# Target attention on eight cores: three short branches into later parts of the tensor engine's loop, and a new order of the last products

## The chip, the cores and the metric

The kernel runs on one Trainium2 chip, as the same program on 8 NeuronCores. Each core takes an eighth of the batch and exchanges nothing with the others. A core has TensorE (PE: matmuls, and its weight loads), VectorE (DVE), ScalarE (ACT), GpSimd (POOL) and a sync engine (SP), which here only issues DMAs and waits. Each engine runs its own list of instructions in order; semaphores order them among each other. The metric is the device time in microseconds of the slowest core.

## The reference

```
q = target_item @ W_q.T                      # (2048, 128) -> 4 heads of 32
k = history_sequence @ W_k.T                 # (2048, 200, 128)
v = history_sequence @ W_v.T
scores = einsum('bhd,bhld->bhl', q, k) / sqrt(32)
scores = where(mask != 0, scores, -inf)
attn = softmax(scores, axis=-1)
out = einsum('bhl,bhld->bhd', attn, v)
return out.reshape(B, 128) @ W_o.T           # (2048, 128)
```

All of it is float32. The history is 200 rows of 128 numbers for each of 2048 batch items, 26.2 MB for a core, and is the only large input. The kernel never makes k or v: W_k is folded into the query (u = q W_k for each head) and W_v into the output projection, so that the history itself is used twice, once transposed against u (the scores) and once as it lies against the attention weights (the context).

## The kernel before

**Tiling.** A core has 256 batch items, in 8 groups of 32. A group's history fills one of four buffers `x`, 13 steps wide (12 of 512 columns and a last one of 256), and comes in several DMA loads: three loads for most groups (steps 0 to 4, 4 to 8, 8 to 13), six for groups 2 and 6, seven for group 7. A unit is a group, but for the last group, which is two units, A1 (steps 0 to 6) and B1 (steps 6 to 13).

**The stages of a unit.** DVE transposes each load into `xT` (L295, `transpose_rows`). PE makes `ps_scores` from `xT` and `keys` on top of a product that adds the mask (`scores`, L517 to L554, in two pieces). DVE takes the maximum (L299). ACT takes the exponential (L413). DVE transposes the probabilities (L308). ACT and POOL, and in unit B1 DVE too, copy them into `weights` (L207, 16 copies in all). PE multiplies `weights` by the history (`weighted`, L556 to L589, in two halves). ACT scales the context (L433), PE transposes it (`transpose_ctx`, L591), ACT copies it into `ctxT` (L438). `project` multiplies it by the folded output weights, for groups 0 to 3 and then for 4 to 7.

**The set-up.** PE waits for the constants (L608, L609), transposes the targets, makes the folded weights and u (L611 to L628), runs six products on zeros (`keep_busy`, L632) and enters the loop. ACT places `keys` from the transposed u.

**The loop.** PE alone has a loop (L643), of two turns. A turn holds the work of units 0, 1 and 2 (second turn: 4, 5 and 6), with parts for one turn only behind a branch: the first block (L650 to L653, units 3's products) is jumped over in the first turn, and the last block (L662 to L674, unit 3's scores and unit 2's products) in the second. After it the last stretch follows as written, from `scores(A1, 0)` to `project(1)`. The other engines' lists have no loop.

**What orders the work.** The order is written out by hand in each engine's list. SP issues the loads of groups 0 to 2 at once, group 3's after `scores_ready` 1 and `early_keys_ready` (L240 to L242), and group g's, from group 4 on, when the context products of group g - 4 are done (L245). DVE takes the loads in turn, and its list stands before each maximum until PE has finished that unit's scores: it takes the maximum of unit u - 1 after the first loads of unit u, so a late `scores` holds back every later transposition.

In the last stretch PE has `weighted(A1, 0)`, then the transposition of group 6's context, then `weighted(B1, 0)`, then the transposition of group 7's context and the projection. ACT has before: its share of the copies of B1, `normalize_ctx(6)`, `copy_ctxT(6)`, then the scaling of unit A1's part of group 7 (`ctx_part`).

Of the kernel before, what the change touches and what calls it, by code (L numbers as in the profile page):

```python
# [34 lines left out]
def target_attention(nc, consts, hist, mask, y):  # L35
# [19 lines left out]
    WHOLE = GROUPS - 1  # L55
# [3 lines left out]
    A1, B1 = range(NU - 2, NU)  # L59
# [14 lines left out]
    COPIES = [(tile, a) for tile in range(TILES) for a in range(A)]  # L74

    def act_copies(u):
        return COPIES[0:6] if u >= B1 else COPIES[0:9]

    def dve_copies(u):
        return COPIES[6:12] if u >= B1 else []  # L80

    def pool_copies(u):
        return COPIES[12:16] if u >= B1 else COPIES[9:16]

    PROJECTED = [(0, 4), (4, GROUPS)]

# [1 line left out]
    with ctx:  # L88
# [108 lines left out]
        def ctx_bank(u):  # L197
            return ps_ctx[u % 4][:, 0:D]
# [207 lines left out]
        def _(act):  # L406
# [20 lines left out]
            def normalize_ctx(g):  # L427
                act.wait_ge(ctx_ready, g + 1)
                act.wait_ge(inverse_ready, g + 1)
                if g >= 2:  # L430

                    act.wait_ge(ctxT_ready, g - 1)
                nc.scalar.activation(ctx_rows[g % 2][:], ctx_bank(g), ACT.Copy,  # L433
                                     scale=inverse[:, g:g + 1]).then_inc(ctx_by_act, 1)

            def copy_ctxT(g):
                act.wait_ge(ctxT_ready, g + 1)
                nc.scalar.copy(ctxT[:, :, GROUP * g:GROUP * (g + 1)].rearrange("p h (n i) -> p h n i", i=PAIR),  # L438
                               ps_trans[:, 0:P].rearrange("p (n h i) -> p h n i", h=H, i=PAIR)).then_inc(ctxT_copied, 1)

            def copy_y(n):
                rows = GROUP * (PROJECTED[n][1] - PROJECTED[n][0])
                act.wait_ge(y_ready, n + 1)
                nc.scalar.copy(y_out[0:rows, n], y_bank[n][0:rows, 0:D]).then_inc(y_copied, 1)
# [54 lines left out]
                                 scale=-1.0).then_inc(rescale_ready, 1)  # L499
            spread_weights(B1)  # L500
            normalize_ctx(WHOLE - 1)
            copy_ctxT(WHOLE - 1)
            act.wait_ge(ctx_ready, A1 + 1)
            act.wait_ge(factor_ready, 1)
            nc.scalar.activation(ctx_part[:], ctx_bank(A1), ACT.Copy, scale=factor[:, 0:1]).then_inc(part_scaled, 1)
            copy_ctxT(LAST)
            copy_y(1)

# [2 lines left out]
        def _(pe):  # L511
# [79 lines left out]
            def transpose_ctx(g):  # L591
                if g == LAST:
                    pe.wait_ge(ctx_by_dve, 1)
                else:
                    pe.wait_ge(ctx_by_act, g + 3 if g < 2 else g - 1)
                pe.wait_ge(ctxT_copied, g + 3 if g < 2 else g - 1)
                nc.tensor.transpose(ps_trans[:, 0:P], ctx_rows[g % 2][:], ident[:]).then_inc(ctxT_ready, 1)  # L597

            def project(n):
# [5 lines left out]
                                            start=(h == 0), stop=(h == H - 1))  # L605
                last.then_inc(y_ready, 1)

            pe.wait_ge(ident_ready, 1)  # L608
            pe.wait_ge(const_loaded, 16)  # L609
            for c in range(CHUNKS):  # L610
# [16 lines left out]
                                        tile_position=(HD * h, 0))  # L627
            last.then_inc(out_product_ready, 1)  # L628
            pe.wait_ge(zeros_ready, 1)

            pe.wait_ge(uT_ready, 1)
            keep_busy(6, ps_y[:])  # L632
            pe.wait_ge(picks_ready, PAIR)
# [9 lines left out]
            with pe.Fori(0, 2):  # L643
                for u in range(LOOPED - 1):
                    scores(u, 0)
                    if u == 2:
                        weighted(u - 1, 0)
                    scores(u, 1)
                    if u == 0:
                        with pe.If_ne(turn, 0):  # L650
                            weighted(LOOPED - 1, 0)
                            transpose_ctx(LOOPED - 2)
                            weighted(LOOPED - 1, 1)  # L653
                    if u == 1:
                        weighted(u - 1, 0)
                        with pe.If_ne(turn, 0):
                            transpose_ctx(LOOPED - 1)
                        weighted(u - 1, 1)
                    if u == 2:
                        transpose_ctx(u - 2)  # L660
                        weighted(u - 1, 1)
                with pe.If_eq(turn, 0):  # L662
                    scores(LOOPED - 1, 0)
                    scores(LOOPED - 1, 1)
                    weighted(LOOPED - 2, 0)
                    transpose_ctx(LOOPED - 3)
                    weighted(LOOPED - 2, 1)
                    pe.sem_inc(keys_ready, -LOOPED)
                    pe.sem_inc(masked_ready, -1)
                    pe.sem_inc(xT_ready, -transposed_until(LOOPED, 0))  # L670
                    pe.sem_inc(weights_by_act, -LOOPED)
                    pe.sem_inc(weights_by_pool, -LOOPED)
                    pe.sem_inc(ctx_by_act, -LOOPED)
                    pe.sem_inc(ctxT_copied, -LOOPED)  # L674
                pe.reg_alu(turn, turn, 1, ALU.add)
# [5 lines left out]
            scores(B1, 1)  # L681
            weighted(WHOLE - 1, 1)
            weighted(A1, 0)
            transpose_ctx(WHOLE - 1)
            weighted(B1, 0)
            transpose_ctx(LAST)
            project(1)

# [36 lines left out]
```

## Time and profile before

| | |
|---|---|
| Time, median of 3 runs | 105.48 us (105.36 to 105.77) |
| The profiled execution's own time | 105.8 us |
| Its slowest core's span (core 6) | 104.2 us |
| Spans of cores 0 to 7 | 102.5, 103.3, 103.9, 103.8, 102.5, 104.1, 104.2, 101.7 us |
| Mean granted TensorE clock, cores 0 to 7 | 0.90, 0.90, 0.91, 0.91, 0.95, 0.89, 0.92, 0.94 |
| Busy on core 6: PE / DVE / ACT / POOL | 75.2 / 74.2 / 44.9 / 26.3 us |
| Bytes moved by DMA on core 6 | 27.13 MB, a mean of 260 GB/s over the span |

Busy time is summed over the span and tells little by itself. What matters is what an engine waited for: a timeline row ends, in brackets, with the idle time before the instruction and what released it. "issue" there means that the profile shows nothing that the engine waited for: neither a semaphore nor data. The queue "q8 instruction" brings TensorE's instructions, and "q1" the data.

### The profile page before, as it was taken

Reading aid. Unit: us, or ns where it says so; the run is one execution under the profiler, and the core shown is the slowest. Engines: PE = TensorE matmul, PEld = TensorE weight load, DVE = VectorE, ACT = ScalarE, POOL = GpSimd, SP = SyncE. Lnnn points to the kernel's source line nnn. Section 1 sums busy time; section 2 is a strip of 40 time slices with the busy share of each in tenths; the row PEclk is TensorE's granted clock in tenths of the full one; section 3 lists DMA queues with packets and bytes.
Section 4 is the critical chain, followed back from the end, with each engine's and each line's share of the span. In section 5 each row is a group of like instructions: output and inputs, shape, how many; then the busy total and the mean of one; then the engine's idle time right before and its main releaser. Section 6 shows DMA issues by size and latency. Waiting matters only on the chain.

```text
span 104.2 us, 3789 instructions; the slowest of 8 cores (101.7 to 104.2 us)
## 1 busy us (share of the span) xinstructions
PE 75.2 (72%) x1534; PEld 51.8 (50%) x1534; DVE 74.2 (71%) x86; ACT 44.9 (43%) x161; POOL 26.3 (25%) x82
## 2 busy tenths in 40 slices
PE   0259574930499985972970599999899998799741
PEld 0133221520147953851760374884886976697630
DVE  3706896699595996699798296199999999627210
ACT  2240179502760295027821806028349028688311
POOL 5602996000600070006001600007015007133000
PEclk9999999995555999999999556999999999999999
DMA  0969999999999999999999999999999970100000
GB/s 6 309 208 302 317 333 319 296 342 344 342 352 303 315 341 357 332 308 324 362 309 326 353 326 334 294 338 343 307 342 307 348 293 13 29 3 6 6 0 25
DMA packets 5485, 27.13 MB, mean 260 GB/s; under 512 B 608, under 2 KB 992, under 8 KB 3552
## 3 DMA queue, kind: packets, MB, share of 16 engines
q1 hardware_dynamic: 5472, 26.95, 79.0%
q8 instruction: 9, 0.15, 0.6%
q14 instruction: 4, 0.03, 0.1%
HBM read 26.81 MB, written 0.13 MB: 259 GB/s over the span
## 4 chain that ended last, share of the span: by engine, by line
PE 39%; DMA 20%; issue 19%; DVE 13%; ACT 4%; SPq 2%; DVEq 0%; ACTq 0%
DMA x<-hist 20%; PE ps_scores L541 17%; PE ps_ctx L576 13%; DVE xT L295 10%; PE ps_scores L549 4%; ACT weights L207 3%; DVE probsT L308 2%; PE ps_trans L597 1%; PE ps_ctx L583 1%; PE ps_ctx L604 1%; PE ps_scores L530 1%; SPq L230 1%; DVE negmax L299 1%; SPq L234 0%; ACT probs L413 0%
## 5 line engine op out<-in xcount | busy, mean ns | idle before, releaser
L295 DVE STREAM_TRANSPOSE xT<-x 128x1024 f32<-128x1024 f32 (+5 forms) x34 | 57.8, 1725 | 11.6 <-DMA x<-hist 11.5
L207 POOL COPY weights<-probsT 32x104 f32<-32x104 f32 (+2 forms) x60 | 15.7, 262 | 63.0 <-DVE probsT L308 49.2
L576 PE MATMUL ps_ctx<-x,weights 128*32 128x128 f32 x768 | 26.1, 284 | 6.6 <-issue 5.7
L541 PE MATMUL ps_scores<-xT,keys 128*32 128x128 f32 (+4 forms) x544 | 27.1, 346 | 3.4 <-issue 1.8
L207 ACT COPY weights<-probsT 32x104 f32<-32x104 f32 (+2 forms) x78 | 20.8, 267 | 13.1 <-DVE probsT L308 10.3
L576 PEld LDWEIGHTS ps_ctx<-x,weights 128*32 128x32 f32 x768 | 21.4, 113 | 4.3 <-issue 3.4
L541 PEld LDWEIGHTS ps_scores<-xT,keys 128*32 128x32 f32 x544 | 17.1, 118 | 12.3 <-issue 8.9
L413 ACT ACTIVATE probs<-ps_scores,negmax 128x416 f32<-128x416 f32 (+2 forms) x9 | 5.1, 571 | 24.3 <-DVE negmax L299 24.3
L299 DVE TENSOR_REDUCE negmax<-ps_scores 128x1 f32<-128x417 f32 (+2 forms) x9 | 4.7, 526 | 7.6 <-PE ps_scores L549 7.6
L530 PE MATMUL ps_scores<-masked,picks 128*128 128x416 bf16 (+2 forms) x9 | 3.3, 362 | 7.3 <-issue 6.0
L308 DVE STREAM_TRANSPOSE probsT<-probs 128x416 f32<-128x416 f32 (+2 forms) x9 | 4.8, 531 | 1.4 <-ACT probs L413 1.4
L453 ACT COPY keys<-x 32x128 f32<-32x128 f32 x16 | 4.8, 302 | 2.3 <-DVE x L319 2.1
L530 PEld LDWEIGHTS ps_scores<-masked,picks 128*128 128x128 bf16 x9 | 0.9, 104 | 9.5 <-issue 9.5
L549 PE MATMUL ps_scores<-xT,keys 128*64 128x32 f32 x128 | 5.4, 229 | 0.0
L549 PEld LDWEIGHTS ps_scores<-xT,keys 128*64 128x64 f32 x128 | 4.5, 142 | 1.6 <-issue 1.6
L597 PEld LDWEIGHTS ps_trans<-ident,ctx_rows 128*128 128x128 f32 x8 | 1.1, 144 | 7.6 <-issue 7.5
L453 ACT COPY keys<-uT 32x128 f32<-32x128 f32 x16 | 4.8, 300 | 0.2
L433 ACT ACTIVATE ctx_rows<-ps_ctx,inverse 128x128 f32<-128x128 f32 x7 | 2.6, 368 | 3.4 <-PE ps_ctx L583 3.3
L611 PE MATMUL ps_trans<-ident,x 128*128 128x128 f32 x2 | 0.7, 434 | 4.6 <-DMA x<-consts 4.6
L438 ACT COPY ctxT<-ps_trans 128x128 f32<-128x128 f32 x8 | 2.1, 261 | 4.1 <-PE ps_trans L597 4.1
L583 PE MATMUL ps_ctx<-x,weights 128*64 128x128 f32 x32 | 3.8, 317 | 0.0
L597 PE MATMUL ps_trans<-ident,ctx_rows 128*128 128x128 f32 x8 | 2.7, 339 | 1.4 <-DVE ctx_rows L401 0.8
(61 smaller groups left out, 45.9 us busy)
## 6 DMA issues: line engine op xcount, KB each, us to landing
x<-hist SPq DMA_DIRECT2D x10, 1024.0 KB, 16.8
x<-hist SPq DMA_DIRECT2D x15, 512.0 KB, 10.5
x<-hist SPq DMA_DIRECT2D x5, 1152.0 KB, 21.1
x<-hist SPq DMA_DIRECT2D x2, 640.0 KB, 19.1
x<-consts SPq DMA_DIRECT2D x1, 384.0 KB, 3.4
x<-hist SPq DMA_DIRECT2D x1, 384.0 KB, 12.9
x<-hist SPq DMA_DIRECT2D x1, 256.0 KB, 12.7
mask_in<-mask SPq DMA_DIRECT2D x1, 200.0 KB, 7.5
```

The lines of the kernel that those rows point to most:

```text
L207: last = engine_copy(weights[g % 2][QUAD * a:QUAD * (a + 1), t0:t1, tile, a, :], probsT[g % 2][QUAD * tile:QUAD * (tile + 1), t0:t1, a, :])
L295: nc.vector.transpose(xT[g % 2][:, c0:c1], x[k][:, c0:c1]).then_inc(xT_ready, 1)
L299: nc.vector.reduce_max(negmax[:, u:u + 1], ps_scores[u % 2][:, score_columns(u).start:S + 1], AX.X, negate=True).then_inc(negmax_ready, 1)
L308: nc.vector.transpose(probsT[g % 2][:, t0:t1].rearrange("p t a m -> p (t a m)"), probs[g % 2][:, t0:t1].rearrange("p t j -> p (t j)")).the ...
L413: nc.scalar.activation(probs[g % 2][:, t0:t1].rearrange("p t j -> p (t j)"), ps_scores[u % 2][:, score_columns(u)], ACT.Exp, bias=negmax[: ...
L453: last = nc.scalar.copy(keys[rows, :, n0:n0 + TILES, a].rearrange("p b n h i -> p b h n i"), uT[c][rows].rearrange("p (b h n i) -> p b h n ...
L530: nc.tensor.matmul(ps_scores[u % 2][:, cols], picks[:, n0:n0 + TILES].rearrange("p n a h b -> p (n a h b)"), masked[:, t0:t1].rearrange("p ...
L541: last = nc.tensor.matmul(ps_scores[u % 2][QUAD * tile:QUAD * (tile + 1), first:first + (full - s0) * QUAD], keys[:, b, n0 + tile].rearran ...
L549: last = nc.tensor.matmul(ps_scores[u % 2][64 * pair:64 * (pair + 1), S - QUAD:S], keys[:, b, n0 + 2 * pair:n0 + 2 * pair + 2].rearrange(" ...
L576: op = nc.tensor.matmul(ctx_bank(u)[QUAD * tile:QUAD * (tile + 1), :], held[:, t, tile].rearrange("p a m -> p (a m)"), x[g % XBUFS][:, at: ...
L583: op = nc.tensor.matmul(ctx_bank(u)[64 * pair:64 * (pair + 1), :], held[:, FULL, 2 * pair:2 * pair + 2].rearrange("p s a m -> p (s a m)"), ...
L597: nc.tensor.transpose(ps_trans[:, 0:P], ctx_rows[g % 2][:], ident[:]).then_inc(ctxT_ready, 1)
```

## The change

It has three parts.

1. On PE, a `visit` is an unconditional branch to a small block (`pad`) that stands in the middle of the loop's code and holds one register move and a branch back. The code around a pad jumps over it with one branch. Two visits (`second_group`, `third_group`) stand at the very start of the PE list, and a third (`fourth_group`) after the set-up's last products. The pads stand ahead of `weighted(0, 0)` of the loop, ahead of `weighted(1, 1)`, and ahead of `weighted(2, 1)` in the block for the first turn only.
2. In the last stretch PE makes `weighted(B1, 0)` before the transposition of group 6's context and no longer after it; ACT scales `ctx_part` before it copies group 6's context and no longer after it.
3. Of B1's 16 weight copies ACT makes 5 for 6, DVE 6 as before, and POOL 5 for 4.

```diff
     def act_copies(u):
-        return COPIES[0:6] if u >= B1 else COPIES[0:9]
+        return COPIES[0:5] if u >= B1 else COPIES[0:9]
 
     def dve_copies(u):
-        return COPIES[6:12] if u >= B1 else []
+        return COPIES[5:11] if u >= B1 else []
 
     def pool_copies(u):
-        return COPIES[12:16] if u >= B1 else COPIES[9:16]
+        return COPIES[11:16] if u >= B1 else COPIES[9:16]
...
             spread_weights(B1)
             normalize_ctx(WHOLE - 1)
-            copy_ctxT(WHOLE - 1)
             act.wait_ge(ctx_ready, A1 + 1)
             act.wait_ge(factor_ready, 1)
             nc.scalar.activation(ctx_part[:], ctx_bank(A1), ACT.Copy, scale=factor[:, 0:1]).then_inc(part_scaled, 1)
+            copy_ctxT(WHOLE - 1)
             copy_ctxT(LAST)
             copy_y(1)
...
+            visited = pe.alloc_register("visited")
+
+            def visit(name):
+
+                nc.br(f"{name}_pad", engines=[mybir.EngineType.PE])
+                nc.switch_bb(f"{name}_home")
+
+            def pad(name):
+                nc.br(f"{name}_past", engines=[mybir.EngineType.PE])
+                with nc.body(f"{name}_pad", valid_engines=[mybir.EngineType.PE]):
+                    pe.reg_mov(visited, 1)
+                    nc.br(f"{name}_home", engines=[mybir.EngineType.PE])
+                nc.switch_bb(f"{name}_past")
+
+            visit("second_group")
+            visit("third_group")
             pe.wait_ge(ident_ready, 1)
             pe.wait_ge(const_loaded, 16)
...
             pe.wait_ge(zeros_ready, 1)
-
+            visit("fourth_group")
             pe.wait_ge(uT_ready, 1)
             keep_busy(6, ps_y[:])
...
                     if u == 1:
+                        pad("second_group")
                         weighted(u - 1, 0)
...
                     if u == 2:
                         transpose_ctx(u - 2)
+                        pad("third_group")
                         weighted(u - 1, 1)
                 with pe.If_eq(turn, 0):
                     scores(LOOPED - 1, 0)
                     scores(LOOPED - 1, 1)
                     weighted(LOOPED - 2, 0)
                     transpose_ctx(LOOPED - 3)
+                    pad("fourth_group")
                     weighted(LOOPED - 2, 1)
...
             weighted(A1, 0)
+            weighted(B1, 0)
             transpose_ctx(WHOLE - 1)
-            weighted(B1, 0)
             transpose_ctx(LAST)
             project(1)
```

PE's list at its start, where the set-up begins (`ps_trans` takes the transposed targets, `ps_ctx` the first folded weights):

```order
-L611 MATMUL ps_trans<-ident,x 128x128 x2
-L615 MATMUL ps_ctx<-x 128x128 x4
-L620 MATMUL ps_y<-x,tgtT 128x512
-L620 MATMUL ps_scores<-x,tgtT 128x512
-L622 MATMUL ps_trans<-ident,x 128x128
-L626 MATMUL ps_ctx<-x 128x128 x4
+L612 UNCONDITIONAL_BRANCH x2
+L627 MATMUL ps_trans<-ident,x 128x128 x2
+L631 MATMUL ps_ctx<-x 128x128 x4
+L636 MATMUL ps_y<-x,tgtT 128x512
+L636 MATMUL ps_scores<-x,tgtT 128x512
+L638 MATMUL ps_trans<-ident,x 128x128
```

Two branches now stand ahead of the first transposition; the products are the same, 16 lines further down in the file. The third branch stands between the last of these products and the six on zeros.

PE's list at its end, from the second half of group 6's products (`ps_trans` takes a transposed context, the last row is the projection), first as it was:

```order
L576 MATMUL ps_ctx<-x,weights 32x128 x24
L583 MATMUL ps_ctx<-x,weights 64x128 x2
L576 MATMUL ps_ctx<-x,weights 32x128 x24
L597 MATMUL ps_trans<-ident,ctx_rows 128x128
L576 MATMUL ps_ctx<-x,weights 32x128 x24
L583 MATMUL ps_ctx<-x,weights 64x128 x2
L597 MATMUL ps_trans<-ident,ctx_rows 128x128
L604 MATMUL ps_ctx<-outW,ctxT 128x128 x4
```

and the same place as it is now:

```order
L576 MATMUL ps_ctx<-x,weights 32x128 x24
L583 MATMUL ps_ctx<-x,weights 64x128 x2
L576 MATMUL ps_ctx<-x,weights 32x128 x48
L583 MATMUL ps_ctx<-x,weights 64x128 x2
L597 MATMUL ps_trans<-ident,ctx_rows 128x128 x2
L604 MATMUL ps_ctx<-outW,ctxT 128x128 x4
```

The 24 products of A1 and the 24 of B1 now stand in a row, and both transpositions behind them.

ACT's list at its end (`weights` are the copies of B1, `ctx_part` the scaled part of unit A1):

```order
-L207 COPY weights<-probsT 32x7x8 x6
+L207 COPY weights<-probsT 32x7x8 x5
 L433 ACTIVATE ctx_rows<-ps_ctx,inverse 128x128
-L438 COPY ctxT<-ps_trans 128x4x32
-L505 ACTIVATE ctx_part<-ps_ctx,factor 128x128
-L438 COPY ctxT<-ps_trans 128x4x32
+L504 ACTIVATE ctx_part<-ps_ctx,factor 128x128
+L438 COPY ctxT<-ps_trans 128x4x32 x2
```

One copy is gone, and the scaling stands ahead of both copies of transposed contexts.

## Rows read from the trace of the kernel before

**Rows 1.** The cores: span in us, granted TensorE clock.

```profile
core 0: 102.5 us, clock 0.897
...
core 2: 103.9 us, clock 0.914
...
core 6: 104.2 us, clock 0.918
```

**Rows 2.** The page, core 6: DMA share of 40 slices in tenths; instruction packets.

```profile
DMA  0969999999999999999999999999999970100000
...
q8 instruction: 9, 0.15, 0.6%
```

**Rows 3.** Timeline, PE, core 6: start, us, line, tile, [idle before <-releaser].

```profile
27.44 0.50 PE L530 MATMUL ps_scores<-masked,picks 128*128 128x416 bf16 x1 [5.74 <-issue]
...
41.65 0.75 PE L576 MATMUL ps_ctx<-x,weights 128*32 128x128 f32 x19 [1.23 <-issue]
...
49.19 2.80 PE L541 MATMUL ps_scores<-xT,keys 128*32 128x256 f32 x63 [1.77 <-issue]
...
58.51 0.37 PE L576 MATMUL ps_ctx<-x,weights 128*32 128x128 f32 x1 [4.48 <-issue]
```

**Rows 4.** Timeline, PE, core 0: the shortest first stall of the eight cores.

```profile
27.25 0.51 PE L530 MATMUL ps_scores<-masked,picks 128*128 128x416 bf16 x1 [2.98 <-issue]
```

**Rows 5.** DMA queues, core 6, 60 to 88 us: packets, MB, share.

```profile
q8 instruction: 1, 0.02, 0.2%
```

**Rows 6.** Waits of PE, core 6, 59 to 88 us: total, times, longest.

```profile
PE ps_scores L541 <- DVE xT L295: 0.4, 1, 0.4
PE ps_scores L530 <- issue: 0.2, 1, 0.2
```

**Rows 7.** Timeline, DVE, core 6: maxima of units 0 and 4, load 2 of group 7.

```profile
22.92 0.55 DVE L299 TENSOR_REDUCE negmax<-ps_scores 128x1 f32<-128x417 f32 x1
...
67.26 0.59 DVE L299 TENSOR_REDUCE negmax<-ps_scores 128x1 f32<-128x417 f32 x1 [3.16 <-PE ps_scores L549]
...
84.12 1.23 DVE L295 STREAM_TRANSPOSE xT<-x 128x1024 f32<-128x1024 f32 x1
```

**Rows 8.** Timeline, DVE, cores 2 and 0: the same load of group 7.

```profile
83.76 1.25 DVE L295 STREAM_TRANSPOSE xT<-x 128x1024 f32<-128x1024 f32 x1 [0.46 <-DMA x<-hist]
...
82.40 1.25 DVE L295 STREAM_TRANSPOSE xT<-x 128x1024 f32<-128x1024 f32 x1 [0.46 <-DMA x<-hist]
```

**Rows 9.** Waits of DVE, core 6, 22.92 to 67.27 us.

```profile
DVE xT L295 <- DMA x<-hist: 6.6, 7, 2.4
DVE negmax L299 <- PE ps_scores L549: 5.4, 3, 3.2
```

**Rows 10.** Timeline, PE, core 6: the set-up.

```profile
4.64 0.66 PE L611 MATMUL ps_trans<-ident,x 128*128 128x128 f32 x2 [4.64 <-DMA x<-consts]
...
11.63 0.81 PE L626 MATMUL ps_ctx<-x 32*128 32x128 f32 x8 [0.50 <-ACT x L470]
13.60 2.72 PE L515 MATMUL ps_y<-zeros 128*128 128x512 bf16 x6 [1.16 <-DVE x L319]
17.67 0.34 PE L530 MATMUL ps_scores<-masked,picks 128*128 128x416 bf16 x1 [1.35 <-ACT keys L453]
```

**Rows 11.** Timeline, all engines, core 6: the last stretch.

```profile
94.83 1.52 PE L576 MATMUL ps_ctx<-x,weights 128*32 128x128 f32 x48
94.83 1.48 ACT L207 COPY weights<-probsT 32x56 f32<-32x56 f32 x6 [0.42 <-DVE probsT L308]
94.85 1.32 DVE L207 COPY weights<-probsT 32x56 f32<-32x56 f32 x6
94.88 1.05 POOL L207 COPY weights<-probsT 32x56 f32<-32x56 f32 x4 [2.52 <-DVE probsT L308]
...
96.96 0.30 PE L597 MATMUL ps_trans<-ident,ctx_rows 128*128 128x128 f32 x1 [0.61 <-ACT ctx_rows L433]
...
97.30 1.52 PE L576 MATMUL ps_ctx<-x,weights 128*32 128x128 f32 x48
...
99.38 0.35 DVE L401 SCALAR_TENSOR_TENSOR ctx_rows<-ps_ctx,factor,ctx_part 128x128 f32<-128x128 f32 x1 [2.14 <-PE ps_ctx L583]
...
99.99 0.30 PE L597 MATMUL ps_trans<-ident,ctx_rows 128*128 128x128 f32 x1 [0.80 <-DVE ctx_rows L401]
```

## Prediction, made before the changed kernel ran

> **What bounds the kernel now.** I read the cores first, then the page's slices, then PE's timeline, then DVE's timeline on several cores, and last the final stretch on all engines.
>
> The cores differ by 2.5 us, and the slowest, core 6, has 104.2 us, 0.3 more than core 2 [rows 1]. The time is that of the slowest, so what one core gains counts only down to the next. The slices of the DMA stand at nine tenths from the fourth to the 32nd, that is to about 83 us [rows 2]. The data stream is full for nearly the whole kernel, and a wait of PE in the middle takes nothing from it as long as loads are issued in time.
>
> PE's timeline has four stalls with the releaser "issue" in the loop's first turn, 5.74, 1.23, 1.77 and 4.48 us, 13.2 in all [rows 3]. Two things say that these are its own instructions arriving late. They stand at even distances. After the second stall 22 of its half's 48 matmul records are still to come (the 19 of its row and three behind the next tile's first); the third has one record of unit 3's scores behind it, the fourth all but one of its half. By the code that makes 22 + 32 + 16 + 1 + 48 + 4 + 1 + 1 = 125 records from the second to the third, and 63 + 16 + 47 = 126 to the fourth, each with its weight load, so some 250 instructions. And nine instruction packets of 0.15 MB together arrive in the span [rows 2], but only one of them between 60 and 88 us, in which all of the second turn lies [rows 5], where PE waits 0.2 us for "issue" [rows 6]. So code comes in blocks of some 250 instructions, one behind the other while the data stream is full, and what has come stays at least for the second turn.
>
> Which wait ends last? DVE at 67.26 us waits 3.16 us for the scores of unit 4, which the stall of 4.48 us held up; from there it runs without a wait to load 2 of group 7 at 84.12 [rows 7]. On cores 2 and 0 the same load is waited for from DMA, at 83.76 and 82.40 [rows 8]. From that start to the span's end it is 103.9 - 83.76 = 20.1 us, 102.5 - 82.40 = 20.1 and, on core 6, 104.2 - 84.12 = 20.1 [rows 1, 7, 8]. So the end is the start of that transposition plus 20.1 us on every one of them: on core 2 and 0 the data stream sets it, and on core 6 lateness of DVE, which goes back to PE's stalls.
>
> **The visits: what they take away.** They bring three of the late blocks while nothing waits. With a block that is there, the stalls 5.74 and 4.48 go, and with the blocks between, which then need only follow in order, 1.23 and 1.77. I count the pads to lie in the 250 instructions that start just ahead of the first stall's target, at the second and at the fourth stall; the last is the nearest call, as its pad stands only one matmul and a transposition behind the place of the fourth stall. What is late next is the data: core 6 can fall from 84.12 to where the load lands, which its own rows don't show and which cores 0 and 2 put at 82.4 to 83.76. As the slowest core counts, and core 2 has nothing late to give back, I take 83.76: a gain of 0.36 us. The bound on the other side is 82.40, a gain of 1.72.
>
> **The visits: what they cost.** The loaded price of a block is a stall of 2.98 [rows 4] to 5.74 us [rows 3], plus up to 0.6 for the branch that began before the last matmul ended; I take 5.7. The first visit begins about 1.1 us in, when no load runs yet; no row has an idle fetch, so from 0.5 (nothing to wait for but the transfer) to 5.7, and I take 2.5. The second meets the first loads: 5.7. PE then waits until 1.1 + 2.5 + 5.7 = 9.3 us, against 4.64 now [rows 10]: 4.7 us late, because the constants hide only the rest. The third visit begins when the products of the set-up end, 12.44 + 4.7 = 17.1 us, and lasts to 22.8. The waits for u (1.16) and keys (1.35) are then over [rows 10]. The six zero products take 2.72, scores of unit 0 some 3.7 at the full clock and up to 5.7 at half of it, as the first piece doubles: they end at 29.2 to 31.3 us instead of 21.7. The first maximum, T0, is then at about 31.4 and no longer at 22.92 [rows 7].
>
> Queued behind that maximum on DVE are all further transpositions. Between the maxima of units 0 and 4 DVE waited 6.6 + 5.4 = 12.0 us [rows 9], so 67.26 - 22.92 - 12.0 = 32.3 us is work; from the maximum of unit 4 to load 2 of group 7 it is 84.12 - 67.26 = 16.9 us without a wait [rows 7]. Load 2 of group 7 can thus not start before T0 + 49.2. With T0 = 31.4 that is 80.6, less than 83.76: the whole lateness is absorbed. It stops being absorbed at T0 = 34.6, and eats the other gains at T0 = 35.9 (below). Behind the third visit stand group 3's loads as well (SP waits for unit 0's scores): eight groups in some 80 us from the third on [rows 2] put the end of group 2's data at about 33 us by even shares, so at 31.4 the stream just stays full. The branches over the pads, five in the loop, cost a few hundredths each; nothing to less than 0.3 us, hidden by DVE.
>
> The Trainium skill speaks against this part. "Runtime: NRT & Kernel Launch", section "Instruction fetch mechanics", says that fetch is purely sequential, that there are only two lines, and that a taken branch out of that window forces a fetch; by it a visited block would be gone again when the loop reaches it, and the change would come out as the second rival below. The same section and "Advanced Engine Details and Errata", "ISA Cache", give TensorE 128 KB in lines of 256 instructions, eight by my division, and rows 5 and 6 agree with that and not with two, since the loop's seven blocks stay for the second turn.
>
> **The last products.** B1's products start at 97.30, after A1's (94.83 + 1.52 = 96.35), a wait for the scaled context and the transposition at 96.96 [rows 11]. In the new order they need A1's end, 96.35, and the copies: ACT 94.83 + 1.48 - 0.25 = 96.06, DVE 94.85 + 1.32 = 96.17, POOL 94.88 + 1.05 + 0.26 = 96.19 [rows 11]. So they start at 96.35, 0.95 us earlier. Then DVE's last scaling starts at 98.43 for 99.38, and needs `ctx_part`, which ACT can make from about 97.3 on, when DVE's factors are there. The price is behind: the transposition of group 6 and its copy on ACT now stand ahead of group 7's transposition. It starts at about 98.2, takes 0.30, its copy some 0.4 to about 98.9, and group 7's transposition is due at 99.99 - 0.95 = 99.04. That just fits. The gain is 0.95, with 0.6 at the other end if the copy comes last, and I take 0.95. This stretch is alike on all cores.
>
> **Sum.** 84.12 falls to 83.76 (0.36), the tail 20.1 to 19.15 (0.95): a span of 102.9 us. The profiled execution has 1.6 us around its span (105.8 - 104.2), which gives 104.5; it lies 0.3 above the median 105.48, so 104.2 us for a median.
>
> **Rivals.**
> - *The visits are dear (slower).* The block behind a visited one is fetched as well, ahead of the next one asked for, so that the second visit waits for two. For it: in the loop each block is asked for ahead. Against it: a second packet in the same queue may follow the first at once. Another 5.7 us makes T0 37.1, load 2 of group 7 starts at 86.3, the span is 86.3 + 19.15 = 105.4 and the time 106.7. It decides from T0 = 35.9, where 85.1 + 19.15 is 104.2 again; and from about 33 on group 3's loads come late for the stream, which adds to it.
> - *The visited blocks are not kept.* Then the early cost stays and the stalls stay: scores of unit 1 at 31.4 + 5.7 = 37.1 instead of 27.44, 9.7 us late, of which PE's own slack in the first turn takes 1 and the tail 0.95: 113 us. Rows 5 and 6 speak against it for blocks reached in order; for one reached by a branch no row does.
> - *Half absorbed.* T0 between 34.6 and 35.9: the tail's gain is left in part, 104.2 to 105.5, centre 104.9.
> - *The tail gives nothing.* The copy of group 6 holds up group 7's transposition by what was gained; then 105.1.
>
> **Chances.** Forecast 0.57, half absorbed 0.13, dear visits 0.15, not kept 0.08, tail without gain 0.07. The measurement tells apart about 0.5%, 0.53 us: faster is below 104.95, slower above 106.0. Faster: 0.55 + 0.08 = 0.63. Slower: 0.13 + 0.07 = 0.20. Same: the rest, 0.17. The forecast's own range is 102.9 (all cores at 82.40) to 104.9; the whole range 103.0 to 106.7 leaves out the case of blocks not kept and some of the dear visits.
>
> **What would show it.** The four issue stalls gone from PE's first turn, and three or more instruction packets in the first 25 us; PE's first transposition near 9 us and a hole of some 5.7 us ahead of the zero products; the maximum of unit 0 near 31 us; DVE waiting for DMA, not for scores, at load 2 of group 7 on most cores; from there to the end 19.15 us, with A1's and B1's products in a row. I am wrong if DVE reaches that load late on all cores, if any stall above 1 us is left at the fourth place, or if the tail stays at 20.1 us.

## The result, and the profile after

The changed kernel takes 113.38 us (median of 4 runs, 112.92 to 114.19) against 105.42 us of the kernel before, measured beside it: a ratio of 1.079, interval 1.071 to 1.087. It is 8 us slower, far outside the forecast range, and close to what the prediction gave the rival of blocks that are not kept, 113 us. For the third visit alone (e4 below) no ratio is given, since three of its four runs fell into the chip's slower state: 109.55 us is the median of all four, and the fast one took 107.61.

The slowest core of the profiled execution is core 2, 111.3 us. First its instruction packets, from the page (queue, packets, MB, share):

```profile
q8 instruction: 16, 0.26, 1.1%
```

Sixteen for nine before [rows 2]: seven blocks were fetched for nothing. PE's timeline of that core shows both halves of the loss (start, us, line, tile, idle before and its releaser):

```profile
15.36 0.66 PE L627 MATMUL ps_trans<-ident,x 128*128 128x128 f32 x2 [15.36 <-issue]
...
30.17 2.72 PE L515 MATMUL ps_y<-zeros 128*128 128x512 bf16 x6 [7.01 <-issue]
...
39.57 0.34 PE L530 MATMUL ps_scores<-masked,picks 128*128 128x416 bf16 x1 [2.59 <-issue]
...
47.71 1.99 PE L576 MATMUL ps_ctx<-x,weights 128*32 128x128 f32 x62 [1.19 <-issue]
...
61.39 0.37 PE L583 MATMUL ps_ctx<-x,weights 128*64 128x128 f32 x1 [3.39 <-issue]
...
71.45 0.34 PE L530 MATMUL ps_scores<-masked,picks 128*128 128x416 bf16 x1 [1.08 <-issue]
```

The first two rows are the visits: the set-up begins at 15.36 us for 4.64 [rows 10], and a hole of 7.0 us stands ahead of the zero products. The others are stalls for code, as in [rows 3], although each of these blocks had been visited or stood behind a visited one: 2.59 us at unit 1's scores, and by the count of records (some 120 to a block) one at each of the next three blocks, 1.19, 0.68 (not shown) and 3.39. At the fourth stall's place of [rows 3] core 2 has none; the other cores have up to 1.2 us there. The 1.08 us in the last row stands at the start of the second turn, where the kernel before had 0.25 on core 6; e9 below, which fetches nothing in its loop, has it too. The branches themselves, all three visits in one row of PE's sequencer (min, median and max in ns):

```profile
L612 PEldq COMPARE_BRANCH  x3: 4607/7202/8395, 1.2 to 22.5; - x3
```

In order of time they took 4.6, 8.4 and 7.2 us. What this does to DVE, and through it to the loads, is in DVE's timeline:

```profile
37.10 0.59 DVE L299 TENSOR_REDUCE negmax<-ps_scores 128x1 f32<-128x417 f32 x1 [8.58 <-PE ps_scores L549]
...
66.97 0.59 DVE L299 TENSOR_REDUCE negmax<-ps_scores 128x1 f32<-128x417 f32 x1 [2.90 <-PE ps_scores L549]
...
75.23 0.59 DVE L299 TENSOR_REDUCE negmax<-ps_scores 128x1 f32<-128x417 f32 x1
...
92.09 1.23 DVE L295 STREAM_TRANSPOSE xT<-x 128x1024 f32<-128x1024 f32 x1
```

The first, the third and the fourth answer to [rows 7]; the second is the maximum of unit 3, which waited 2.90 us for scores that the stall of 3.39 us had held up. The maximum of unit 0 comes at 37.10 for 22.92, that of unit 4 at 75.23 for 67.26, and load 2 of group 7 is transposed at 92.09 for 84.12, without waiting for data. So of the 14.2 us that are lost at the first maximum 8.0 are left at the fifth, and they stay to the end. SP waits for unit 0's scores before it issues group 3, 21.7 us in all, and in the window 30 to 45 us the stream runs dry (busy tenths and GB/s, 40 slices of 0.375 us):

```profile
DMA  8999999999957743212100509689959979929919
GB/s 262 350 360 415 404 369 401 358 341 322 295 197 292 309 180 139 101 49 98 55 27 27 66 0 197 197 284 437 262 218 437 306 240 350 328 44 240 262 66 393
```

From about 35 us it falls, and from 36 to 39 us little moves. From load 2 of group 7 to the end it is 111.3 - 92.09 = 19.2 us, for 20.1 before.

### The profile page after: what moved, and what is told of

Read it like the earlier page. It is cut to its first block, busy times and chain, and to the rows that moved or that the text cites. A ratio compares the mean times of both kernels' runs of the same rounds, so it can differ in the third digit from the quotient of the medians.

```text
span 111.3 us, 3803 instructions; the slowest of 8 cores (105.2 to 111.3 us)
## 1 busy us (share of the span) xinstructions
PE 73.4 (66%) x1534; PEld 50.6 (45%) x1534; DVE 73.7 (66%) x86; ACT 44.6 (40%) x160; POOL 26.6 (24%) x83
## 4 chain that ended last, share of the span: by engine, by line
PE 47%; issue 28%; DVE 14%; DMA 5%; ACT 3%; DVEq 0%; ACTq 0%
PE ps_scores L541 18%; PE ps_ctx L576 15%; DVE xT L295 12%; DMA x<-consts 5%; PE ps_scores L549 4%; PE ps_y L515 2%; PE ps_ctx L583 2%; PE ps_y L636 2%; ACT weights L207 2%; PE ps_scores L530 1%; PE ps_trans L597 1%; DVE probsT L308 1%; PE ps_ctx L604 1%; PE ps_ctx L631 1%; DVE uT L319 1%
## 5 line engine op out<-in xcount | busy, mean ns | idle before, releaser
L295 DVE STREAM_TRANSPOSE xT<-x 128x1024 f32<-128x1024 f32 (+5 forms) x34 | 57.2, 1717 | 4.2 <-DMA x<-hist 4.2
L576 PE MATMUL ps_ctx<-x,weights 128*32 128x128 f32 x768 | 24.8, 274 | 2.8 <-issue 1.9
L576 PEld LDWEIGHTS ps_ctx<-x,weights 128*32 128x32 f32 x768 | 20.4, 110 | 5.1 <-issue 4.1
L515 PE MATMUL ps_y<-zeros 128*128 128x512 bf16 x6 | 2.7, 623 | 7.0 <-issue 7.0
L319 DVE STREAM_TRANSPOSE x<-ps_y 128x512 f32<-128x512 f32 x1 | 0.7, 716 | 7.0 <-PE ps_y L636 7.0
```

The costliest lines, as they stand in the source:

```text
L295: nc.vector.transpose(xT[g % 2][:, c0:c1], x[k][:, c0:c1]).then_inc(xT_ready, 1)
L515: nc.tensor.matmul(spare, zeros[:, 0:P], zeros[:, 0:spare.shape[1]], start=True, stop=True)
L576: op = nc.tensor.matmul(ctx_bank(u)[QUAD * tile:QUAD * (tile + 1), :], held[:, t, tile].rearrange("p a m -> p (a m)"), x[g % XBUFS][:, at: ...
```

## The experiments

In what follows, "block" is a stretch of some 250 instructions that arrives as one packet. Blocks 0 and 1 are there at the start (the kernel before fetches its first block just ahead of unit 1's scores); the pads lie in blocks 2, 4 and 6. All ratios are to the kernel before, measured beside the run. "In order" and "leaps" are explained with e8 and e9.

| run | visited | packets | maximum of unit 0 | time, median | ratio and interval |
|---|---|---|---|---|---|
| before | none | 9 | 22.9 | 105.42 | |
| the change | 2, 4, 6 | 16 | 37.1 | 113.38 | 1.079 (1.071 to 1.087) |
| e1 | none, new tail | 9 | | 104.67 | 0.991 (0.987 to 0.995) |
| e2 | 2, 4, 6 | 16 | 37.6 | 114.61 | 1.085 (1.079 to 1.091) |
| e3 | 2 | 9 | 23.4 | 105.23 | 0.996 (0.993 to 0.999) |
| e4 | 6 | 11 | 27.8 | 109.55 | |
| e5 | 2, 4 | 13 | 29.5 | 108.56 | 1.029 (1.021 to 1.037) |
| e6 | 4 | 11 | 23.6 | 104.37 | 0.989 (0.980 to 0.998) |
| e12, e6 again | 4 | 11 | | 105.09 | 0.994 (0.990 to 0.999) |
| e7 | 2, later 4 | 13 | 28.2 | 108.47 | 1.028 (1.019 to 1.038) |
| e9 | leaps 2, 4, 6 | 9 | 38.3 | 112.13 | 1.064 (1.047 to 1.081) |
| e13 | leaps 2, 4 | 9 | 30.0 | 105.19 | 0.998 (0.993 to 1.002) |
| e8 | in order 2, 3, 4, 5, new tail | 9 | 23.9 | 103.99 | 0.983 (0.976 to 0.991) |
| e14, e8 again | the same | 9 | 23.2 | 104.26 | 0.989 (0.984 to 0.993) |
| e11 | in order, old tail | 9 | 23.3 | 105.16 | 0.997 (0.992 to 1.001) |
| e10 | pads, no visit | 9 | 22.5 | 104.68 | 0.992 (0.987 to 0.996) |
| e15 | pads, no visit, new tail | 9 | 22.9 | 103.68 | 0.984 (0.979 to 0.989) |

### The two halves of the change: e1 and e2

e1 is the kernel before with parts 2 and 3 of the change, here their core:

```diff
-        return COPIES[0:6] if u >= B1 else COPIES[0:9]
+        return COPIES[0:5] if u >= B1 else COPIES[0:9]
...
-            copy_ctxT(WHOLE - 1)
             act.wait_ge(ctx_ready, A1 + 1)
...
+            copy_ctxT(WHOLE - 1)
             copy_ctxT(LAST)
...
+            weighted(B1, 0)
             transpose_ctx(WHOLE - 1)
-            weighted(B1, 0)
```

> The kernel before with parts 2 and 3 of the change alone (the new order of the last products and of ACT's scaling, and the 5/6/5 split of B1's copies), no visits. Every theory that puts the loss on the visits expects the gain of the tail here: from load 2 of group 7 to the end 19.15 us for 20.1, 0.9 us less in all, 104.5 us. The theory that the copy of group 6's context takes the gain back expects 105.1 to 105.4.

Measured 104.67, ratio 0.991: 0.95 us of 105.5, by the interval 0.6 to 1.3. e2 is the change without these lines.

> The kernel before with part 1 alone, the three visits. If the parts add up: the changed kernel's 113.4 plus the tail's 0.9, so 114.3 us; 16 instruction packets as in the changed kernel, and the four issue stalls still there. If the tail part had a share in the loss, it is under 113.4.

Measured 114.61, and 16 packets. The halves add up (113.4 + 1.0), so the visits alone cost 9 us.

### Is a visited block kept? e3 and e4

A theory N says that a block reached by a branch is not kept for the loop, a theory K that it is. e3 keeps only `visit("second_group")` at the start and its pad.

> Only the first visit and its pad (the block of the first stall's target). Theory N, a block reached by a branch is not kept for the loop: 11 instruction packets (9, the visited one and the one behind it), the first stall still 3 to 6 us, PE's set-up begun at about 6 us instead of 4.5, 106 to 107.5 us. Theory K, visited blocks are kept and only crowd each other out when there are three: 9 or 10 packets, the first stall gone, the three others still there, 104.5 to 105.7 us.

Nine packets, and the waits of PE on its slowest core, the longest ones:

```profile
PE ps_scores L541 <- DVE xT L295: 10.8, 7, 4.6
PE ps_trans L626 <- DMA x<-consts: 5.8, 1, 5.8
PE ps_scores L530 <- issue: 4.5, 2, 3.4
```

The issue waits that are left belong to unit 3's scores (46.80 us, 3.40) and to the loop's second turn (57.70 us, 1.11). None stands ahead of unit 1's: theory N falls, for block 2 was kept. The visit took 4.0 us, and the set-up began only 1.1 us later than before (5.75 for 4.64 [rows 10]), as the rest lay in the wait for the constants.

e4 keeps only `visit("fourth_group")`, after the set-up's last products.

> Only the third visit and its pad (the block of the fourth stall), after the set-up's last products. Theory N: 11 instruction packets, the four stalls still there, a hole of 6 to 7 us ahead of the zero products, the maximum of unit 0 at 27 to 29 us, 107 to 109 us. Theory K: 9 or 10 packets and the fourth stall (4.48 us on the slowest core before) gone; the maximum of unit 0 just as late; 105 to 106 us.

Eleven packets, and on the slowest core the first stall is 4.94 us and the fourth 3.65: block 6 was fetched again. So K falls too. One visited block is kept and another is not, each alone.

### Which visits spoil what? e5, e6 and e7

e5 is e2 without the third visit; e6 has only the second; e7 has the first at the start and the second after the set-up's last products, when block 3 has landed:

```diff
             visit("second_group")
-            visit("third_group")
...
-            visit("fourth_group")
+            visit("third_group")
```

> The first and the second visit as in the change, no third, the tail as before. The first visit alone was kept. Theory W (a visited block is kept when it lies directly behind blocks that are held, and a jump over a gap is fetched for nothing): here the second visit is asked for while the block between is still coming. If W counts that as adjacent, 9 instruction packets and no first stall; if the jump spoils what the first visit brought, 14 to 15 packets, the first stall back (2 to 6 us) and PE's set-up begun at 15 us, 110 us or more. The rival S (the third visit is what throws everything out) expects 9 or 10 packets, the first three stalls gone, 106 to 108 us.

> Only the second visit (the block of the second stall, three further on than what is held at the start). W: not kept; 11 packets, the four stalls all there (first 3 to 6 us), PE's set-up begun at about 6 us, 106 to 107.5 us. S: kept; 9 packets and the second and third stall (1.2 and 1.8 us before) gone, first stall still there.

> The first visit at the start, and the second one moved to the place of the third, after the set-up's last products (about 12.5 us), when the block behind the first visited one has landed; no third. W: now no gap; 9 packets, no first stall, the block behind the visited one lands by 26 us, so the second and third stall gone too; a hole of 6 to 7 us ahead of the zero products, 105 to 107 us. If it is not kept even so: 11 or more packets and stalls of 1 us and more at the second and third place.

Packets: 13, 11 and 13. In e5 and e7 unit 1's stall is back (4.4 and 5.1 us on the slowest core), although block 2 had been visited and, as e3 shows, would have been kept. For e7, PE on its slowest core:

```profile
20.74 2.72 PE L515 MATMUL ps_y<-zeros 128*128 128x512 bf16 x6 [6.99 <-issue]
...
33.24 0.50 PE L530 MATMUL ps_scores<-masked,picks 128*128 128x416 bf16 x1 [5.14 <-issue]
...
47.95 0.86 PE L576 MATMUL ps_ctx<-x,weights 128*32 128x128 f32 x24 [3.10 <-issue]
```

That refutes theory W in the form in which I had it: block 4 bordered on what was held (0 to 3), and yet it was not kept, and blocks 2 and 3 were lost with it. S falls as well, since without the third visit it is no better. The counts are exact for a new theory, R: a block that is missing at a branch takes the place two behind the block one branches from, and the one after it the next place. A place is one of those in which the engine holds blocks. From block 0, block 2 lands in its own place. Block 4 lands in block 2's, and its follower in block 3's. Going on from block 0 or 1, the engine then fetches 2 and 3 anew, which throws out 4 and 5. So e6 has 9 + 2, e4 9 + 2, e7 9 + 4. For the change the count would be 9 + 6, and 16 were measured; that one packet is left open below.

e6 surprises in another way: 104.37 us in two runs, though nothing was kept. Its expectation had been 106 to 107.5.

### The test of the place: e9 and e13

e9 visits the same three blocks at the start, but each from the one before it, so that every jump is two blocks:

```diff
-            def pad(name):
+            def pad(name, then):
...
-                    nc.br(f"{name}_home", engines=[mybir.EngineType.PE])
+                    nc.br(then, engines=[mybir.EngineType.PE])
...
             visit("second_group")
-            visit("third_group")
...
-            visit("fourth_group")
...
-                        pad("second_group")
+                        pad("second_group", "third_group_pad")
...
-                        pad("third_group")
+                        pad("third_group", "fourth_group_pad")
...
-                    pad("fourth_group")
+                    pad("fourth_group", "second_group_home")
```

> The same three blocks visited at the very start, but each from the one visited before it (start to first pad, first to second, second to third, third back to the start), so that every jump goes two blocks on and none four or six; tail as before. Theory R (what a missing target takes is the place two behind the block one branches from, and it is kept only if that is its own place): all three kept, 9 instruction packets, no issue stall over 1.2 us in the loop, at the price of a set-up begun at about 22 us; the maximum of unit 0 at 38 to 40 us, 107 to 111 us. Rival Q (it is kept only if it borders on what is held when one is back at the start, whatever one branches from): the same as after the two and three visits, 13 to 16 packets and the stalls in the loop, 113 us or more.

Page and waits of PE on the slowest core:

```profile
q8 instruction: 9, 0.15, 0.7%
...
PE ps_trans L626 <- issue: 23.6, 1, 23.6
PE ps_scores L541 <- DVE xT L295: 8.4, 7, 2.8
...
PE ps_scores L530 <- issue: 1.1, 1, 1.1
```

Nine packets and no stall in the loop but 1.1 us at its second turn: all three blocks were kept, with the same pads as in e2, where none was. e2 makes its third visit later than e9; the clean pair is e5 and e13 (below), with the same two blocks visited at the start, 13 packets and 9, in which only the place one branches from differs. That is as R has it and not as Q. The time lies 1 us above what the expectation gave for R.

It also shows what lateness costs by itself, as its loop has no stalls. The maximum of unit 0 is at 38.34 us, the stream stands still from about 37 to 40.5 us (window 30 to 45 us, slices as above), and the time is 112.13:

```profile
DMA  9889889999967653110000000000689999929559
...
91.12 1.25 DVE L295 STREAM_TRANSPOSE xT<-x 128x1024 f32<-128x1024 f32 x1 [0.76 <-DMA x<-hist]
```

Load 2 of group 7 is waited for from the stream, at 91.12 where core 2 had it at 83.76 [rows 8].

e13 makes two leaps only (`pad("third_group", "second_group_home")`, no third pad).

> Two leaps at the start (start to the first pad, from there to the second, from there back), so that four of the loop's blocks are kept and PE's set-up begins at about 15 us, as with two visits from the start (108.56 us, maximum of unit 0 at 29.45, blocks not kept). Tail as before. If lateness of the first maximum is absorbed up to about 34 us, as the prediction's step says, and the two visits lost their 3 us by the stalls that stayed: 9 packets and 105.0 to 105.8 us. If the lateness itself costs: 107 us or more.

Measured 105.19 us, ratio 0.998, with nine packets. e5 has the same lateness (29.5 against 30.0), but not the blocks, and takes 108.56. So a first maximum seven microseconds late is absorbed, or nearly (the pads alone are worth 0.9 us, see e10, which e13 doesn't show). The refetching costs e5 3.4 us on top of it: it makes four more fetches, and its stalls of 4.4, 0.7, 3.7 and 2.0 us come after lateness has used up the slack.

### Walking through the blocks in order: e8, e11 and e14

By R a block that PE's sequencer (the part of it that issues the instructions) has already asked for can be visited cheaply, and visiting it asks for the next. e8 visits block 2 at the start, 3 after the set-up's last products, 4 ahead of unit 1's scores and 5 ahead of `weighted(0, 0)`:

```diff
             visit("second_group")
-            visit("third_group")
...
-            visit("fourth_group")
+            visit("block_3")
...
+                    if u == 1:
+                        visit("third_group")
+                    if u == 2:
+                        pad("block_3")
                     scores(u, 0)
...
                         pad("second_group")
+                        visit("block_5")
...
                     scores(LOOPED - 1, 0)
+                    pad("block_5")
                     scores(LOOPED - 1, 1)
...
-                    pad("fourth_group")
```

> The change's tail, and four visits that walk through the blocks one by one, each made when the visited block should already be there: the first visit at the start as in the change; the block behind it after the set-up's last products; the next before unit 1's scores; the next before weighted(0, 0). The last two stand in the loop and are made in both turns. W: each visit costs under 0.6 us and asks for the next block early; 9 packets in all, no issue stall over 1.2 us in the first turn, DVE waits for DMA and not for scores at load 2 of group 7 on most cores, 103.4 to 104.4 us. If a taken branch spoils what is held in any case, over 11 packets and 105.5 us or more.

Measured 103.99 us, faster than the kernel before and than e1. The visits (the same view as for the change, six executions as two stand in the loop) and what PE waited for on the slowest core:

```profile
L612 PEldq COMPARE_BRANCH  x6: 163/284/3958, 1.1 to 72.2; - x6
...
PE ps_scores L541 <- DVE xT L295: 11.1, 6, 2.4
...
PE ps_scores L530 <- issue: 1.7, 2, 1.1
...
PE ps_ctx L576 <- issue: 1.0, 2, 0.6
```

All stalls over 1.2 us are gone, and PE waits for DVE instead. But the expectation that DVE would then wait for data at load 2 of group 7 on most cores failed: on four of the eight it waits for unit 6's scores, 0.75 to 1.80 us, where the kernel before has at most 0.20. PE and DVE of the slowest core:

```profile
70.95 1.08 PE L541 MATMUL ps_scores<-xT,keys 128*32 128x128 f32 x32 [2.21 <-DVE xT L295]
...
73.10 2.79 PE L576 MATMUL ps_ctx<-x,weights 128*32 128x128 f32 x48 [0.48 <-issue]
...
83.24 0.59 DVE L299 TENSOR_REDUCE negmax<-ps_scores 128x1 f32<-128x417 f32 x1 [1.80 <-PE ps_scores L549]
```

From 73.1 to 75.9 us the granted clock was 0.50 (1.2 GHz), after PE had waited 2.21 us for DVE and 0.48 us at the visit that stands in the second turn too, and the 48 products took 2.79 us for 1.52. No core of the kernel before, of e10 or of e15 shows such a stretch there. e11 is e8 with the old tail.

> The four visits in order without the tail's new order. If parts add up: 103.99 plus the tail's 0.9, so 104.9 us; 9 packets and no issue stall over 1.2 us in the first turn. If the in-order visits give nothing by themselves, 105.4.

Measured 105.16, ratio 0.997, an interval that holds 1: the visits in order bring 0.4 us, and by the interval 0 to 0.8. It is not the price of the stalls alone, as the visits have one of their own: on e11's slowest core, too, DVE waits 1.0 us for unit 6's scores behind a stretch of 2.79 us. e14 repeats e8 beside e15.

> The four visits in order with the new tail once more, with more rounds, beside the kernel of the next run. As before: 103.8 to 104.2 us. The visits' own share is what it is faster than the next run.

Measured 104.26.

### Moved block boundaries: e12, e10 and e15

> The kernel with only the second visit once more, with more rounds: it came out at 104.37 in two runs, although its visited block was fetched again and the stalls stayed. If that was chance: 105.4 to 106 us. If it is real: 104.2 to 104.8.

With ten runs 105.09, ratio 0.994 (0.990 to 0.999): some of e6's gain was chance, but not all. e10 keeps the three pads in the loop and has no visits.

> The three pads in the loop and the branches over them, but no visit at all; tail as before. It moves every block boundary by 3 to 9 instructions. If that is harmless: 9 packets, the four stalls, 105.4 us within 0.5. If the visit of one block that was faster than before (104.4) owed it to the moved boundaries: 104.5 us here as well.

104.68 us, 0.992, an interval that leaves out 1, without any visit. e15 adds the new tail.

> The change's pads and branches over them and its new tail, without any visit. The pads alone gave 104.68 and the tail alone 104.67; if both are real and add up: 103.8 us, and then the four visits in order add nothing. If the pads' gain was the run's own scatter: 104.6 us, as for the tail alone.

103.68 us, 0.984: the best kernel measured, and simpler than the change. Measured beside it, e8's visits (104.26) add nothing. Where the gain may come from shows at unit 3's scores. First the kernel before, core 6:

```profile
45.98 0.35 PE L530 MATMUL ps_scores<-masked,picks 128*128 128x416 bf16 x1
47.04 0.38 PE L541 MATMUL ps_scores<-xT,keys 128*32 128x256 f32 x1 [0.71 <-DVE xT L295]
```

(the stall of 1.77 at 49.19 [rows 3] comes next), and then e15, its slowest core:

```profile
47.00 0.34 PE L530 MATMUL ps_scores<-masked,picks 128*128 128x416 bf16 x1 [2.55 <-issue]
47.27 4.58 PE L541 MATMUL ps_scores<-xT,keys 128*32 128x256 f32 x64
```

A few instructions more ahead of it move the block's boundary from one product behind the wait for DVE to just ahead of it. The two waits then lie side by side, the block is entered at 47.0 for 49.2, and the next is asked for as much sooner: the fourth stall, 2.2 to 4.5 us on the eight cores before, is 0 to 2.4 in e15. In e10 it is 0 to 0.9 us on seven cores, but 3.9 on the slowest. That it is this which gives the 0.8% is argued from these rows; no run moves the boundary alone, without the branches.

## Why the prediction was wrong

**The bound.** That the stream of data sets the end on some cores, and on others DVE's lateness behind PE's stalls, was read rightly. The size is not settled. The prediction gave the stalls' removal 0.36 us, with 1.72 as the bound on the other side, and e11 measures 0.4 (0 to 0.8), but the agreement is partly luck: e11's visits hold its slowest core in a new place (unit 6's scores). The pads alone, in e10, bring 0.9 us (0.4 to 1.4), if by the shorter fourth stall, then more than 0.36. And 83.76 us, core 2's start of load 2 of group 7, was no floor: in e15, where DVE waits for that load from the stream on five cores, it starts at 81.4 to 82.8.

**The tail.** Right, term by term: 0.95 us forecast, 0.95 measured (e1, 0.6 to 1.3), 19.15 us forecast from load 2 of group 7 and 19.2 in the changed kernel. Group 7's transposition was released by ACT's copy of group 6's context, as close as forecast. On core 2 of the changed kernel:

```profile
102.80 3.13 PE L576 MATMUL ps_ctx<-x,weights 128*32 128x128 f32 x96
...
106.50 0.35 DVE L401 SCALAR_TENSOR_TENSOR ctx_rows<-ps_ctx,factor,ctx_part 128x128 f32<-128x128 f32 x1 [1.23 <-PE ps_ctx L583]
...
107.10 0.30 PE L597 MATMUL ps_trans<-ident,ctx_rows 128*128 128x128 f32 x1 [0.54 <-ACT ctxT L438]
```

A1's and B1's 96 records run in a row. This answers to [rows 11].

**The step that failed first: "with a block that is there".** The prediction took for granted that a visited block stays, on the strength of the second turn, which fetches nothing [rows 5, 6]. But that turn's blocks had all been reached in order. The text saw it ("for one reached by a branch no row does"), and still gave the rival 0.08. The runs show that staying depends on the jump: two blocks on is kept (e3, e9, e13), four or six on is not (e4 to e7), and in e5 and e7 it took blocks that had been kept with it. This step put at nothing what e2 against e9 shows as some 2.5 us (two runs of e9) and e5 against e13 as 3.4 us. "Runtime: NRT & Kernel Launch", section "Instruction fetch mechanics", in the Trainium skill says that a taken branch out of the window forces a fetch and speaks of two lines. Its warning pointed the right way; its window of two does not fit e9, which keeps six blocks that were fetched ahead of the loop.

**The step that failed next: the visits' price.** Forecast 2.5 + 5.7 + 5.7, measured 4.6 + 8.4 + 7.2 us. The first was set too near the low bound: 3.2 to 5.3 in the runs, even with the stream hardly begun. The second met the block behind the first one in the queue, as the dear-visits rival had it, but for some 2 us more and not for another 5.7 (8.0 to 9.0 on the eight cores, where e7's second visit, with nothing else coming, took 5.9 to 7.2); that this rival's first maximum, 37.1, came out to the tenth is luck, as its one large term stands for three smaller ones (e6, where block 4 comes first, shows nothing of the kind: its set-up starts at 5.1 to 7.1 us and the maximum of unit 0 is at 23.6). So the maximum of unit 0 came at 37.1 and not at 31.4. The 113 us that the rival of blocks not kept was given is near the measured time by luck as well, as it was worked out with a first maximum at 31.4 and unit 1's scores at 37.1, which came at 39.57. The branches over the pads, put at a few hundredths each, took 0.16 to 0.18 us on core 2; they were hidden, as e10 is no slower than the kernel before.

**What held.** The absorption. The forecast put its end at 34.6 for DVE and said that group 3's loads come late from about 33. e13 at 30.0 loses nothing against the kernel before, and e9 at 38.3 loses 6.6 us by lateness alone, some 4 us of it in the stream's hole. DVE's chain was right too: the changed kernel has 92.09 = 37.10 + 49.2 + 5.8, where 49.2 is the work forecast, and 5.8 is what DVE still waited for scores in between (2.48 and 2.90 us of it at units 2 and 3), because stalls stayed.

So the 9 us of the visits are two things of the same origin: the first maximum 14 us late with the hole that this makes (e9: 6.6 us with nothing else wrong), and the refetching in the loop on top of it (e2 against e9, 2.5 us; e5 against e13, 3.4 us).

## What to carry to other kernels

Before hiding instruction fetches, ask what waits behind the fetch: here a loop's first turn stalled 13 us for code, and the runs that took such stalls away or shortened them gained 0.4 to 0.9 us, since the data stream set the pace, while 14 us of lateness at the start emptied that stream. If code is to be fetched ahead by short branches, step through the blocks in order, each when it is already due, look for what the branches delay in later turns, and count the packets of the instruction queue afterwards: every one above the number of blocks was for nothing. And compare with the same padding without any branch taken, because moved boundaries alone can be worth as much.

## What the runs showed of the hardware

- TensorE's code came in blocks of some 250 instructions (16 KB by 0.15 MB in nine packets). Entering one asks for the next (e8: four visits in order, nine packets and no stall over 1.2 us). Under a full data stream a branch to a missing block took 5.9 to 8.0 us (e2, e4, e7, the change), and 8.0 to 9.5 where another block was still coming (the second visit of the change, e2 and e5, and the later leaps of e9 and e13, e9's in the row below). With the stream just starting it took 3.2 to 5.3.
- A branch to a block that was there took 0.16 to 0.4 us (e8), return included some 0.5.
- Where a missing block goes seems to depend on the block one branches from: two on was kept, four and six on were not. The packet counts fit "two places behind" in e3, e4, e6, e7, e9 and e13. By that count the change would have 15, and 16 came. With two visits made in direct succession (the change, e5) one packet more came in the set-up, 5 in the first 30 us of e5 against 4 in e7; it may be block 3 a second time, and this was not settled. Jumps of three blocks to a missing one were not tried.

```profile
L619 PEldq COMPARE_BRANCH  x3: 192/8370/8733, 5.7 to 23.1; - x3
```
